# Layer 0 main attention: the row sums come out of the exponential's ScalarE pass

### What does this kernel compute?

```python
# 16 heads of 64, 512 tokens per core, width 128
q, k = rope(x_n @ Wq.T + bq), rope(x_n @ Wk.T + bk)
v = x_n @ Wv.T + bv
probs = softmax(q @ k.T / sqrt(64))     # per head, over 512 keys
x = x + (probs @ v) @ Wo.T + bo
```

### Which lines change?

The second pass over the exponentials (L644) is left out. The exponential's own ACTIVATE (L634) is given the accumulator output that the Copy had, so ScalarE makes the exponentials and the row's sum in one pass, followed by the read of the accumulator. Three waits move with it. The exponential of unit u now waits for the reciprocal of unit u - 8 before it may write the sum's slot. The signal `e_ready` comes after the accumulator's read. VectorE's reciprocal, still in step u + 3 (renamed `INV`), waits for `e_ready` of unit u in place of the sum. The sum is taken of the exponentials as ScalarE computes them, and not of those rounded to bf16.

```diff
@@ class Attention
-    COPY, EXP, SUM, SCALE, VALUE, HEAD_COPY, OUT = 1, 2, 3, 4, 8, 9, 10
+    COPY, EXP, INV, SCALE, VALUE, HEAD_COPY, OUT = 1, 2, 3, 4, 8, 9, 10
     STEPS = NU + OUT
     SCORES, EXPS, TURNED, STATS = 4, 8, 2, 8
-    ACT_SUMS = (0, 1)
...
-        self.junk, self.junk_act = s.sb("junk", [P, T], BF16), s.sb("junk_act", [P, T], BF16)
+        self.junk = s.sb("junk", [P, T], BF16)
...
@@ def scalar
                 act.wait_ge(self.shifted, u + 1)
                 if u >= self.EXPS:
                     self.wait_turned(act, u - self.EXPS)
-                act.activation(self.ex[:, u % self.EXPS, :], self.sc[:, u % self.SCORES, :], ACT.Exp).then_inc(self.e_ready, 1)
-            u = i - self.SUM
-            if 0 <= u < self.NU and u % 2 in self.ACT_SUMS:
-                act.wait_ge(self.e_ready, u + 1)
-                n = sum(x % 2 in self.ACT_SUMS for x in range(u))
-                if n:
-                    act.wait_ge(self.summed_act, n)
                 if u >= self.STATS:
                     act.wait_ge(self.inv_ready, (u - self.STATS) // 2 + 1)
                 with self.k.nc.allow_low_precision(reason="the reference rounds the sum"):
-                    act.activation(self.junk_act[:, :], self.ex[:, u % self.EXPS, :], ACT.Copy,
-                                   accum_out=self.stat(self.tot, u)).then_inc(self.summed_act, 1)
+                    act.activation(self.ex[:, u % self.EXPS, :], self.sc[:, u % self.SCORES, :], ACT.Exp,
+                                   accum_out=self.stat(self.tot, u)).then_inc(self.e_ready, 1)
             yield
...
@@ def vector
-            u = i - self.SUM
-            if 0 <= u < self.NU and u % 2 not in self.ACT_SUMS:
+            u = i - self.INV
+            if 0 <= u < self.NU and u % 2:
                 dve.wait_ge(self.e_ready, u + 1)
...
-            if 0 <= u < self.NU and u % 2:
-                self.wait_summed(dve, u)
                 if u >= self.STATS:
                     dve.wait_ge(self.scaled, u - self.STATS + 1)
                 dve.reciprocal(self.stat(self.inv, u - 1, 2), self.stat(self.tot, u - 1, 2)).then_inc(self.inv_ready, 1)
```

More of the change, by code:

```diff
@@ L518, in __init__ @@
         (self.bias_ready, self.proj_ready, self.proj_copied, self.rotated, self.qk_ready, self.v_ready,
-         self.s_ready, self.s_copied, self.shifted, self.e_ready, self.summed_act, self.summed_dve, self.inv_ready,
+         self.s_ready, self.s_copied, self.shifted, self.e_ready, self.inv_ready,
          self.scaled, self.o_ready, self.o_copied, self.y_ready, self.dve_done) = (
@@ L522, in __init__ @@
              "bias_ready", "proj_ready", "proj_copied", "rotated", "qk_ready", "v_ready", "s_ready", "s_copied",
-             "shifted", "e_ready", "summed_act", "summed_dve", "inv_ready", "scaled", "o_ready", "o_copied", "y_ready",
+             "shifted", "e_ready", "inv_ready", "scaled", "o_ready", "o_copied", "y_ready",
              "dve_done"))
         self.turned = [s.sem(f"att_turned{i}") for i in range(self.EXPS)]
-    def wait_summed(self, eng, u):
-        n = sum(x % 2 in self.ACT_SUMS for x in range(u + 1))
-        if n:
-            eng.wait_ge(self.summed_act, n)
-        if u + 1 - n:
-            eng.wait_ge(self.summed_dve, u + 1 - n)
     def wait_turned(self, eng, u):
```

### What did one profiled run look like?

How to read it: one execution, slowest core, us unless ns; L and a number is a source line. 1 busy time by engine, 2 the same in 40 slices (tenths; PEclk the granted TensorE clock), 3 DMA queues, 4 the chain that set the end, 5 groups by cost and what they waited for, 6 DMA issues and landing times. The chain is left out here.

```text
span 647.4 us, 6665 instructions; the slowest of 8 cores (642.2 to 647.4 us)
## 1 busy us (share of the span) xinstructions
PE 548.5 (85%) x1709; PEld 260.1 (40%) x1720; DVE 472.2 (73%) x955; ACT 320.4 (49%) x681; POOL 263.9 (41%) x266
## 2 busy tenths in 40 slices
PE   3977787897988988778999999779779998878978
PEld 2444343342544443344444444434344333333433
DVE  3898888467777796454767564279956869999996
ACT  0436788575557898413232222121333959757440
POOL 0462235232893454300000000000122979999994
PEclk9997698768987697886999999789597889979889
DMA  8950002222123122323021300100012413342210
GB/s 254 358 195 1 1 1 43 57 50 41 26 48 62 37 43 56 66 78 103 0 99 49 98 0 0 26 8 0 0 44 88 153 58 96 104 122 70 67 51 17
DMA packets 44838, 43.22 MB, mean 67 GB/s; under 512 B 36184, under 2 KB 37472, under 8 KB 44032
## 3 DMA queue, kind: packets, MB, share of 16 engines
q1 hardware_dynamic: 44800, 42.79, 23.1%
HBM read 34.05 MB, written 0.34 MB: 53 GB/s over the span
## 5 line engine op out<-in xcount | busy, mean ns | idle before, releaser
L2408 DVE TENSOR_TENSOR_SCAN s_ss_st<-s_ss_da,s_banks 128x512 f32<-128x512 f32 x64 | 75.3, 1208 | 1.4 <-ACT s_ss_da L2331 0.4
L658 POOL TENSOR_SCALAR s_exps<-s_exps,s_inv 128x512 bf16<-128x512 bf16 x64 | 45.3, 715 | 61.8 <-DVE s_inv L728 61.8
L970 POOL TENSOR_TENSOR s_loc_work<-s_loc_work,s_loc_tot 128x384 f32<-128x384 f32 x32 | 28.0, 874 | 49.5 <-DVE s_loc_tot L1104 49.5
L711 DVE TENSOR_SCALAR_CACHE_REDUCE s_scores<-s_att_s 128x512 bf16<-128x512 f32 x64 | 43.5, 680 | 5.7 <-PE s_att_s L603 5.6
L2596 PE MATMUL s_banks<-s_hid,s_experts 128*128 128x512 f32 x64 | 34.6, 667 | 13.4 <-DVE s_norm_sq L2658 13.4
L279 POOL TENSOR_TENSOR s_sc_n_rstd<-s_sc_n_var,held_pack 128x4 f32<-128x4 f32 x3 | 3.0, 1007 | 101.8 <-DVE s_sc_n_var L273 101.8
L2476 POOL TENSOR_TENSOR s_ss_hc<-s_ss_st,s_ss_cs 128x512 f32<-128x512 f32 x32 | 40.6, 1270 | 8.5 <-DVE s_ss_st L2408 8.3
L634 ACT ACTIVATE s_exps<-s_scores 128x512 bf16<-128x512 bf16 x64 | 39.8, 622 | 6.7 <-DVE s_scores L714 6.5
L1504 DVE TENSOR_TENSOR s_hid<-s_gate,s_u_ps 128x512 f32<-128x512 f32 x32 | 21.9, 685 | 28.1 <-PE s_u_ps L1423 25.0
L2481 POOL TENSOR_TENSOR s_ss_hc<-s_ss_st,s_ss_cs 128x512 f32<-128x512 f32 x31 | 40.3, 1301 | 3.3 <-DVE s_ss_st L2408 3.3
L644 ACT ACTIVATE s_junk_act<-s_exps 128x512 bf16<-128x512 bf16 x64 | 39.5, 618 | 0.1
(11 more groups left out here) (476 smaller groups left out, 1285.8 us busy)
## 6 DMA issues: line engine op xcount, KB each, us to landing
s_ss_cs<-held_c SPq DMA_DIRECT2D x32, 256.0 KB, 3.1
s_experts<-in_moe SPq DMA_DIRECT2D x8, 768.0 KB, 4.4
held_pack<-in_pack SPq DMA_DIRECT2D x1, 4947.5 KB, 39.8
s_experts<-in_moe SPq DMA_DIRECT2D x8, 512.0 KB, 5.1
held_pack_early<-in_pack_early SPq DMA_DIRECT2D x1, 3050.0 KB, 25.7
held_pack_early<-in_pack_early SPq DMA_DIRECT2D x1, 1357.0 KB, 8.3
held_packb<-in_packb SPq DMA_DIRECT2D x1, 1320.2 KB, 13.4
held_pack_early<-in_pack_early SPq DMA_DIRECT2D x1, 1024.0 KB, 15.9
```

The lines of the kernel that those rows point to most:

```text
L658: pool.tensor_scalar(row, row, self.stat(self.inv, u), 1.0, ALU.mult, ALU.mult).then_inc(self.scaled, 1)
L711: dve.tensor_scalar(row, self.s_ps[u % 2][:, :], 1.0, MASKED, ALU.mult, ALU.max, accum_out=top).then_inc(self.s_copied, 1)
L2408: dve.tensor_tensor_scan(self.st[:, r, c, way], self.da[:, u % self.DEEP, c, way], self.dbu[:, c, way], 0.0, ALU.mult, ALU.add).then_inc(s ...
```

### What were the times without the change?

| | us |
|---|---|
| median of 3 runs | 650.66 (647.8 to 667.89) |
| the profiled execution, its own time | 649.14 |
| span of its slowest core, core 0 | 647.4 |
| spans of the other seven cores | 642.2 to 644.5 |
| end of layer 0 on core 0 (last instruction starts) | 283.56 |
| first and last exponential L634 on core 0 | 91.4, 266.2 |

### What happened to the run time?

Change in run time: -1.6%.

| | before | after |
|---|---|---|
| median, us | 650.25 (4 runs) | 639.18 (4 runs, 638.43 to 639.53) |
| the profiled execution, us | 649.14 | 639.53 |
| mean span of the eight cores, us | 643.8 | 635.6 |
| slowest core of the profile | core 0, 647.4 | core 4, 637.7 |

The ratio is 0.9843, with a 95% interval of 0.9822 to 0.9864. The forecast was 643.1, a gain of 6.0 us on the profiled execution; the gain was 9.6. One of the four executions before (667.89 us) ran in a slower state, in which the cores of one die have a lower clock; ratios and intervals leave such executions out, so they are not quotients of the medians.

The account below looks back on a forecast made before the run. No one engine was taken to bound layer 0's attention stretches; it changes every 20 us. Terms 1.2 + 0.4 + 1.5 + 0.9 + 0.3 + 0.9 + 0.8 = 6.0 us off 649.14 gave 643.1; range 638.5 to 647.5.

Parts of the forecast that it names:

- What the change removes: On ScalarE: 64 Copy passes go, 39.5 us of busy time; by their spacing of 0.52 us each, 33 us freed.
- What would show it: Signs in the later profile, including ScalarE's busy time down 39 to 40 us; clock under 0.8 in full stretches refutes.
- first row of groups (91 to 107, 108.39): Layer 0: 1.2 us from waits at the reciprocal, 0.4 from TensorE's wait for ScalarE's copy L1023.
- first feed-forward (109 to 127, 147.29): Layer 0: nothing at 109 to 127; 1.5 us at 147.29, where VectorE waits before L1116, for which TensorE stands.
- projections (157 to 188): Layer 0: VectorE free about 0.9 us sooner, GpSimd's whole row shifts, gain 0.9; later waits there give 0.
- up to the second groups (200.74): Layer 0 at 200.74 us: a wait of 0.33, VectorE being what TensorE waits for next; gain 0.3 us.
- second row of groups (204 to 254.28): Layer 0: 0 at 204 to 220 (TensorE at low clock), 0.9 at 220 to 244, 0.8 at 254.28.
- 220 to 244 us: two waits, 0.9 in all: Layer 0's stretch with VectorE nearly full: two waits at the reciprocal, both counted, gain 0.9 us.
- a rival 10.8 us of loss: TensorE's clock falls to the low level at 220 to 244 us, 10.8 us more: 653.9; chance 0.10.
- Blocking by the scaling passes: Rival: GpSimd's earlier scaling blocks VectorE, doubling the subtraction's 3.5 us loss: 646.6; chance 0.08.
- Everything counts: Rival: all 21.2 us of VectorE's waits lay on the path: 627.9; chance 0.07.
- Hidden anyway: Rival: TensorE uses up each freed wait some us later, nothing is left: 649.1; chance 0.20.

Follow-up runs that it names:

- e5: The changed kernel with a dead plain Copy pass, without accumulator, kept on ScalarE for all 64 units: 646.77 us, 0.9936 of the kernel before.
- e3: The changed kernel, but the reciprocal waits for one exponential more, later than in the changed kernel, earlier than before: 644.42 us, 0.9902 of the kernel before.
- e6: The changed kernel with a dead plain Copy pass only for the 33 units beside the local-attention groups: 649.77 us, 0.9956 of the kernel before.
- e7: The changed kernel with a dead plain Copy pass only for the 31 units outside the local-attention groups: 643.54 us, 0.9888 of the kernel before.
- e4: The kernel before with reciprocal and scaling one step later, the Copy pass still making the sum: 650.33 us, 1.0008 of the kernel before.
- e8: The changed kernel with VectorE's subtraction of the maximum folded into the exponential (bias, scale -1); output differs from the reference: 635.19 us, 0.9763 of the kernel before.
- e9: The changed kernel with the eight copies of the heads moved from VectorE to ScalarE: 642.75 us, 0.9892 of the kernel before.

### Why was the prediction right, and where it was not?

The prediction named the right outcome (a gain under 2%, from the waits at the reciprocal and ScalarE's time) and was 3.6 us short of the gain, 9.6 against 6.0. Two things are in these 3.6: one term that was too small, and a change of the clock that the forecast had put at nothing.

- *What the change removes.* 33 us of ScalarE by spacing was right (31.2). But under "What would show it" stood 39 to 40 us of busy time; that was the sum of the group, and contradicts the spacing that the prediction itself had used.
- *The accumulator costs nothing.* Right: 622 to 623 or 624 ns. The added wait for the reciprocal of eight units ago shows in no row: 15.2 us of 15.2 before the exponential are the subtraction's.
- *The waits at the reciprocal go.* Right, 19.8 to 1.6. That the waits of VectorE for TensorE take their place was mostly wrong: it is ScalarE that waits, 8.7 us more.
- *The terms.* At like clock, by the parts between landmarks:

| part | predicted gain, us | measured, us |
|---|---|---|
| first row of groups (91 to 107, 108.39) | 1.6 | 1.5 |
| first feed-forward (109 to 127, 147.29) | 1.5 | 1.8 |
| projections (157 to 188) | 0.9 | 0.7 |
| up to the second groups (200.74) | 0.3 | 0.4 |
| second row of groups (204 to 254.28) | 0.9 + 0.8 = 1.7 | 2.7 (2.2 to 2.3 by the pair of equal clock) |
| last feed-forward | 0 | 0.4 |
| whole section | 6.0 | 7.5 |

  The mis-sized term is "220 to 244 us: two waits, 0.9 in all", with 204 to 220 put at 0. It was read from the waits of the reciprocal alone, 0.9 us. ScalarE was busy for 22.27 of 24 us there, and what a full engine costs does not all stand in one wait: e5 has the reciprocal's wait away and the pass kept, and there this part gains 1.6 in place of 2.7; in the first row of groups it loses 0.2 where the changed kernel gains 1.5. So the 1.6 for the first row came out right by luck: 1.2 of it was credited to the wait at the reciprocal, and it is ScalarE's time. With the release late and the time free (e3) that row gains 1.2, with the release early and the pass kept nothing.
- *The two causes.* With the pass kept (e5) the early release brings 4.6 of 7.5, and the freed time the other 2.9. e3, with the freed time and a late release, brings 5.4; as it put back 7.8 of 18.2 us of waits, a part of that is still the release, and what the freed time gives with none of it wasn't measured. e6 and e7 place the share of the freed time: 2.5 to 3 us, all beside the groups. In the first feed-forward and the projections the release counts by itself, as forecast: e5 has -1.9 and -0.6 there (the changed kernel -1.8 and -0.7), with all 64 passes in place.
- *The clock.* The forecast gave it nothing, and a rival 10.8 us of loss. It went the other way: the section has 3.4 us less at the low level on the mean core (52.5 to 49.1; the two other profiles of the changed kernel have 47.4 and 45.2), worth 3.4 x 0.34 = 1.2, and 10.2 less from core 0 of before (58.0) to core 4 of after (47.8), the cores that set the two times. Their sections are 192.9 and 182.7 us, so 10.2 apart: 7.5 from the change, and about 2.7 from where the low clock fell; the section starts 0.6 later on the second. So the missing 3.6 are 1.5 of the change, 2.7 of the clock, less 0.6. How much of the low clock fell on these two cores is luck as far as these runs show, and the forecast had no term for it; by the mean of the eight spans the gain is 8.2. The stretch 216 to 241 has 0.89 on core 0, over the 0.8 at which I would have called the forecast wrong.
- *Layer 0 ends 4 to 9 us sooner on every core, later layers the same.* The mean is 8.1, but core by core it is 3.8 to 11.6, outside the range on four cores. The later layers are the same on the mean (361.3, 361.1) and range from 356.9 to 363.1 singly.
- *The rivals.* Blocking by the scaling passes didn't come: the subtraction's group went from 26.0 us to 26.8. "Everything counts" fell: of 18.2 us less waiting 7.5 to 9.6 came out. "Hidden anyway" fell for this change, but e4 came near it, where the same wait went, the work stayed and the scaling moved too. By the Trainium skill's sentence in Perfetto Trace Analysis (Identifying the Most-Contended Engine) that the engine with the highest occupancy is to be improved first, ScalarE at 49% was no target; the time disagrees, by 1.6%. The same page's remark that the contended engine may change between regimes is what e6 and e7 show, at 2.5 us between the same half of the passes here and there.

### What carries over to other kernels?

Price freed engine time by the stretch in which it is freed: 31 passes of ScalarE outside the groups were worth nothing, 33 beside them 2.5 us. Where an engine is over 90% busy in a stretch, don't take the one wait that names it as its price; in e5 that wait, 1.2 us in the first row of groups, is gone, 1.1 us stand at the next line, and the row is no shorter. And on a kernel whose cores differ by 6 us with their clock, judge a change of 1% by means over cores and by parts of equal clock, not by the slowest core of one trace.

### What did the runs show of the hardware that I had not expected?

An exponential of 128x512 with its bias taken from memory and a scale of -1 took 714 ns (e8), the same with neither 623, both with an accumulator: 0.09 us more for each. Which of the two operands costs it wasn't tried. The same copy of 128x512 from PSUM took 588 ns on ScalarE (e9) and 682 on VectorE (e5), by their groups:

```profile
L623 ACT ACTIVATE s_att_q<-s_att_o 128x512 bf16<-128x512 f32 x8 | 4.7, 588 | 1.0 <-PE s_att_o L583 1.0
```

```profile
L691 DVE CAST s_att_q<-s_att_o 128x512 bf16<-128x512 f32 x8 | 5.5, 682 | 1.4 <-PE s_att_o L584 1.4
```

One us at the 1.2 GHz level cost this section, in which five engines wait for each other, 0.34 us of length; the mean over its parts, not a price for TensorE alone. By kernel the slope is 0.16 to 0.39, but for e4, whose cores differ by 3.4 us only.
